# Shares stored across a block boundary, the last relative stores on two queues, and four result banks in the second experts

## The diff under test

The wait for the stored shares moves from the end of block e0 to SyncE's stream in f0, ahead of the first read; the turned shares are kept in the buffer of the logits. In a1, for sequence 63 alone, ScalarE issues four of the eight stores, and in the slots from 64 on SyncE's read stands after its stores. In f1 the results have four banks in place of two.

```diff
@@ expert_scores @@
-            by_expert, turned = sb("by_expert", [P, NE, B]), sb("turned", [P, NE * B])
+            by_expert, turned = sb("by_expert", [P, NE, B]), logits[:, :, :].rearrange("q j c -> q (j c)")
...
-                    sp.dma_start(rows, turned[:, :].rearrange("r (c t) -> r c t", t=P)).then_inc(stored, 16)
-                    sp.wait_ge(stored, 16)
+                    sp.dma_start(rows, turned.rearrange("r (c t) -> r c t", t=P)).then_inc(stored, 16)
@@ scored_experts, SyncE @@
                 by_group = s_dram.rearrange("e (g t q) -> g e t q", t=GB, q=P)
+                sp.wait_ge(stored, 16)
@@ experts @@
-        y_ps = ps("y", 2)
+        YB = 4
+        y_ps = ps("y", YB)
...
-                        wait(pe, x_ready, NE * g + e - 1)
+                        wait(pe, x_ready, NE * g + e + 1 - YB)
...
-                        own, dst = slice(P * t, P * (t + 1)), y_ps[e % 2][:, D * t:D * (t + 1)]
+                        own, dst = slice(P * t, P * (t + 1)), y_ps[e % YB][:, D * t:D * (t + 1)]
...
-                            out=x_all[:, n, :], in0=y_ps[e % 2][:, D * t:D * (t + 1)], scalar=scores[:, n, e, :],
+                            out=x_all[:, n, :], in0=y_ps[e % YB][:, D * t:D * (t + 1)], scalar=scores[:, n, e, :],
@@ relative_attention @@
+        def late(n):
+            return isinstance(n, int) and n >= B
+        def by_scalar(n):
+            return isinstance(n, int) and n == B - 1
@@ relative_attention, SyncE @@
                 def write_relative(n, p, half):
-                    if inside(n, 0, B):
+                    if inside(n, 0, B) and not (half == 1 and by_scalar(n)):
...
                 def slot(n, p):
                     o = 1 - p
-                    read_relative(n - 2, p)
+                    if not late(n):
+                        read_relative(n - 2, p)
                     write_relative(n - 1, o, 0)
                     read_queries(n + 2, p)
                     write_relative(n - 1, o, 1)
+                    if late(n):
+                        read_relative(n - 2, p)
                     write_queries(n + 3, o)
@@ relative_attention, ScalarE @@
+                def write_relative(n, p):
+                    if inside(n, 0, B) and by_scalar(n):
+                        act.wait_ge(rel_copied, 4 * n + 4)
+                        for c in range(QC // 2, QC):
+                            act.dma_start(r_written[p][c], rel_all[p][c:P:QC, :, HD * c:HD * (c + 1)]
+                                          ).then_inc(r_out[p], 16)
...
                     copy_rows(n - 1)
+                    write_relative(n - 1, o)
                     exp(n, 3)
```

More of the change, by code:

```diff
@@ L948, in _, with expert_scores @@
                     tanh(s)
-def expert_scores(nc, name, B, io, logits, actor, scores, gate, ident, s_dram=None, loads=(), loads_in=None):
+def expert_scores(nc, name, B, io, logits, actor, scores, gate, ident, s_dram=None, stored=None, loads=(), loads_in=None):
     with ExitStack() as ctx:
@@ L974, in expert_scores @@
         if s_dram is not None:
-            by_expert, turned = sb("by_expert", [P, NE, B]), sb("turned", [P, NE * B])
+            by_expert, turned = sb("by_expert", [P, NE, B]), logits[:, :, :].rearrange("q j c -> q (j c)")
             turn_ps = ctx.enter_context(nc.psum_tensor(f"{name}_turn_ps", [P, NE * B], F32))
-            scores_ready, turn_ready, turn_copied, stored = sem("scores_ready"), sem("turn"), sem("copied"), sem("stored")
+            scores_ready, turn_ready, turn_copied = sem("scores_ready"), sem("turn"), sem("copied")
         def by_token(t):
@@ L1009, in _ @@
                     act.wait_ge(turn_ready, 1)
-                    nc.scalar.activation(turned[:, :], turn_ps[:, :], ACT.Copy).then_inc(turn_copied, 1)
+                    nc.scalar.activation(turned, turn_ps[:, :], ACT.Copy).then_inc(turn_copied, 1)
             @block.tensor
@@ L1109, in _, with scored_experts @@
                                             ALU.mult).then_inc(step, 1)
-def scored_experts(nc, name, B, x_high, x_low, x_all, s_dram, w_in, w_down, stats, tables, staged, staged_in):
+def scored_experts(nc, name, B, x_high, x_low, x_all, s_dram, stored, w_in, w_down, stats, tables, staged, staged_in):
     G, M, RING, LAG, BANKS = B // GB, M0, 7, 4, 3
@@ L1995, in flamingo_kernel @@
             s_dram = nc.dram_tensor("expert_shares", [NE, B * P], F32).ap()
+            stored = layer.enter_context(nc.semaphore("shares_stored"))
             with ExitStack() as early:
@@ L2004, in flamingo_kernel @@
             staged = [layer.enter_context(nc.sbuf_tensor(f"staged{k}", list(t.shape), F32)) for k, t in enumerate(table_in)]
-            expert_scores(nc, "e0", B, io, logits, actor, scores, gates[:, 1:2], ident, s_dram,
+            expert_scores(nc, "e0", B, io, logits, actor, scores, gates[:, 1:2], ident, s_dram, stored,
                           list(zip(staged, table_in)), tables_in)
-            scored_experts(nc, "f0", B, x_high, x_low, x_all, s_dram, [w_gate, w_up], w_down, stats, tables, staged,
+            scored_experts(nc, "f0", B, x_high, x_low, x_all, s_dram, stored, [w_gate, w_up], w_down, stats, tables, staged,
                            tables_in)
```

## What the kernel has to compute

```python
# layer 0: experts with a share for every token (0 where an expert isn't chosen)
    for e in range(E):                                   # E = 8, I = 336
        g = jnp.einsum('bsh,ih->bsi', hidden_states, gate_w[e])
        u = jnp.einsum('bsh,ih->bsi', hidden_states, up_w[e])
        y = jnp.einsum('bsi,hi->bsh', jax.nn.silu(g) * u, down_w[e])
        out = out + scores[..., e:e + 1] * y
# layer 1: attention with relative values (16 heads of 8)
        out = jnp.einsum('bhqk,bhkd->bhqd', attn, v)
        out = out + jnp.einsum('bhqk,qkd->bhqd', attn, rel_v)
# layer 1: experts, top 2 of 8, H = 256
        h = jnp.einsum('td,edh->teh', xt, W1)
        h = jnp.square(jax.nn.relu(h))
        y = jnp.einsum('teh,ehd->ted', h, W2)
        out = jnp.einsum('te,ted->td', combine, y)
```

## Baseline

| what | value |
|---|---|
| median of 3 runs | 2166.19 us (2165.21 to 2171.11) |
| the profiled execution | 2167.3 us, its span 2165.3 us |
| TensorE matmul | 2034.1 us busy, 94% of the span |
| VectorE | 1895.2 us busy, 88% |
| ScalarE | 1579.7 us busy, 73% |
| GpSimd | 1573.0 us busy, 73% |
| mean granted TensorE clock | 0.971 |
| f0 begins on TensorE | at 525.39 us of the span |
| a1 ends, by the last statistics on VectorE | at 1766.98 us |
| f1 begins on TensorE | at 1814.57 us |

### Its profile

The page is one execution under the profiler, slowest core; times in us unless marked ns, Lnnn a source line. Parts: engine busy times, 40 slices in busy tenths (PEclk is TensorE's granted clock), DMA queues, the critical chain, the costliest instruction groups (busy, mean ns, idle before and its releaser), DMA issues. The chain is left out here.

```text
span 2165.3 us, 82956 instructions
## 1 busy us (share of the span) xinstructions
PE 2034.1 (94%) x28380; PEld 1569.5 (72%) x28380; DVE 1895.2 (88%) x4324; ACT 1579.7 (73%) x3515; POOL 1573.0 (73%) x1456
## 2 busy tenths in 40 slices
PE   3999999977999999999999799999999957999999
PEld 2788888854666666666666699999999944666666
DVE  6899999986888888888888689999999968888888
ACT  3788888875555555555655678888888856888887
POOL 1577777642666666666666799999999933888887
PEclk9999999987999999999999899999999978999999
DMA  5000000002322222222220355555555520000000
GB/s 179 16 7 6 7 6 6 7 2 65 110 86 86 78 82 88 78 82 89 79 78 30 63 83 89 84 89 86 89 87 87 82 59 1 15 10 15 10 15 15
DMA packets 476587, 121.41 MB, mean 56 GB/s; under 512 B 431895, under 2 KB 446871, under 8 KB 475876
## 3 DMA queue, kind: packets, MB, share of 16 engines
q1 hardware_dynamic: 476228, 120.41, 24.8%
q10 hardware_dynamic: 288, 0.07, 0.0%
HBM read 106.51 MB, written 13.89 MB: 56 GB/s over the span
## 5 line engine op out<-in xcount | busy, mean ns | idle before, releaser
L1286 POOL TENSOR_TENSOR f_low<-f_hidden,f_high 128x512 f16<-128x512 f32 x336 | 442.6, 1323 | 217.1 <-ACT f_high L1218 215.3
L1244 DVE TENSOR_TENSOR f_hidden<-f_hidden,f_share 128x512 f32<-128x512 f32 x336 | 372.4, 1109 | 0.0
L1433 POOL TENSOR_TENSOR f_low<-f_hidden,f_high 128x512 f16<-128x512 f32 x256 | 297.0, 1161 | 74.6 <-ACT f_high L1376 74.0
L1224 ACT ACTIVATE f_act_out<-f_gate 128x512 f32<-128x512 f32 x336 | 200.5, 597 | 192.6 <-PE f_gate L1188 192.5
L1267 DVE SCALAR_TENSOR_TENSOR f_hidden<-f_up,f_act_out 128x512 f32<-128x512 f32 x336 | 229.6, 684 | 83.6 <-PE f_up L1188 52.1
L1218 ACT ACTIVATE f_high<-f_hidden 128x512 f16<-128x512 f32 x336 | 210.4, 626 | 72.8 <-DVE f_hidden L1244 71.5
L1198 PE MATMUL f_y<-w_high,f_high 128*128 128x128 f16 x1344 | 242.5, 219 | 2.2 <-POOL f_low L1286 2.2
L1198 PE MATMUL f_y<-w_low,f_high 128*128 128x128 f16 x1344 | 242.4, 219 | 0.0
L1198 PE MATMUL f_y<-w_high,f_low 128*128 128x128 f16 x1344 | 242.4, 219 | 0.0
L1810 POOL TENSOR_TENSOR a_q_head_high<-a_q_t_high,a_head_mask 128x2048 f16<-128x2048 f16 x64 | 232.9, 3640 | 7.2 <-DVE a_q_t_low L1860 3.2
L1810 POOL TENSOR_TENSOR a_q_head_low<-a_q_t_low,a_head_mask 128x2048 f16<-128x2048 f16 x64 | 233.0, 3640 | 0.0
(11 more groups left out here) (279 smaller groups left out, 8173.7 us busy)
## 6 DMA issues: line engine op xcount, KB each, us to landing
f_share<-expert_shares SPq DMA_DIRECT2D x128, 256.0 KB, 3.2
a_q_pos<-queries SPq DMA_DIRECT2D x64, 512.0 KB
f_share<-expert_shares SPq DMA_DIRECT2D x128, 128.0 KB, 2.9
relative_values<-a_rel_all SPq DMA_DIRECT2D x512, 8.0 KB
f_share<-expert_shares SPq DMA_DIRECT2D x128, 32.0 KB, 1.8
queries<-a_q_parts SPq DMA_DIRECT2D x64, 64.0 KB, 3.2
a_rel<-relative_values SPq DMA_DIRECT2D x64, 64.0 KB, 2.1
out_x<-x_all SPq DMA_DIRECT2D x16, 256.0 KB, 2.0
```

What stands on the lines that cost most here:

```text
L1224: nc.scalar.activation(act_out[m % RING][:, :], gate_ps[m % BANKS][:, :], ACT.Silu, scale=1.0 / WSCALE).then_inc(act_ready, 1)
L1244: nc.vector.tensor_tensor(hidden[r][:, :], hidden[r][:, :], share[k][:, :, :].rearrange("p t q -> p (t q)"), ALU.mult).then_inc(scaled, 1)
L1286: nc.gpsimd.tensor_tensor(low[r][:, :], hidden[r][:, :], high[r][:, :], ALU.subtract).then_inc(low_ready, 1)
L1433: nc.gpsimd.tensor_tensor(low[k][:, :], hidden[k][:, :], high[k][:, :], ALU.subtract).then_inc(low_ready, 1)
```

## A guess before measuring

TensorE was taken as the limit inside the experts and always full, so gains come at seams: 1.9 + 3.4 + 0.3 = 5.6 us, from 2166.2 to 2160.6 us, range 2158.6 to 2163.6.

## On the chip

About level: a run takes 0.47% less time than it did.

| | before | after |
|---|---|---|
| median of 9 runs each | 2169.22 us (2165.21 to 2171.54) | 2158.57 us (2157.06 to 2162.28) |
| ratio, 95% interval | | 0.9953 (0.9944 to 0.9962) |
| span of the profiled execution | 2165.3 us | 2156.8 us |
| f0's first matmul | 525.39 | 523.66 |
| VectorE adds the last result of f0, start | 1190.54 | 1190.63 |

The kernel became faster by 0.47%, 10.2 us by the ratio (8.2 to 12.1). The median of before is that of nine runs here; that of the first three was 2166.19 us. The two spans differ by 8.5 us. The moments in the table split that: up to f1's first matmul only 2.0 us had been won, and 6.5 us came inside f1. The page of the profile says little of it: TensorE's matmul rows are busy 94% of the span in both.

The account below looks back on a forecast made before the run.

Parts of the forecast that it names:

- Within 0.3%: Whole kernel: a gain inside the bound of 0.3% (6.5 us), called most likely, chance 0.66.
- over 0.3%: Whole kernel: faster by more than the bound of 0.3% (6.5 us), chance 0.30.
- the term put smallest: Second experts (f1): TensorE waits for a bank once, 0.6 us; two more banks give 0.3 us, nothing in steady state.
- The shares (1.9 us): Seam before the first experts (f0): moving the wait for the stored shares past the block boundary gains 1.9 us.
- The first step: Start of f0: TensorE starts about 1.9 us earlier, at 523.5 in place of 525.39; SyncE's first read stays hidden.
- the step that the early start is kept: First experts (f0): the start about 1.9 us earlier counts whole, as 1.9 us, in the summed gain.
- The end of the attention (3.4 us): End of a1: SyncE and ScalarE issue four stores each, last read at about 1758.2; gain 3.4 us to the statistics.
- is still done before that of 63 needs the engines: End of a1: the read of sequence 62 slips 0.7 us to 1755.5, yet 62 finishes before 63 needs the engines.
- The rival to the forecast: At f0's start or the changed seam: clock low 22 us longer, losing 11 us, 2171.6 us; slower given 0.04.

## Afterwards

### Why the prediction was partly right

The forecast was 5.6 us (2160.6 us, range 2158.6 to 2163.6), made of 1.9 us for the shares stored past the block boundary, 3.4 us for the last stores of the second attention and 0.3 us for the four result banks of the second experts. Measured were 2158.57 us and a ratio of 0.9953, 10.2 us: right in direction, short by almost half. That the median lies on the very edge of the range is luck: the range stands for a gain of 2.6 to 7.6 us from the 2166.19 us of three runs, and nine runs of the kernel before gave 2169.22 us. The gain itself, 8.2 to 12.1 us, lies outside. "Within 0.3%" was given 0.66 and "over 0.3%" 0.30, and it was 0.47%.

**The main cause was the term put smallest.** The prediction said that TensorE waits for a result bank (the piece of PSUM that holds one expert's result until VectorE has added it) just once in the second experts, 0.6 us, and that two more banks give 0.3 us and "nothing in the steady state". That step failed. Four banks gave about 6 us: each of the 16 groups of tokens took 21.48 us with two banks and 21.08 us with four, the first a little more in either. With the four banks alone the kernel took 0.9963 of before's time (0.9952 to 0.9975) and the groups 21.08 us. With the whole change and two banks again the groups took 21.48 us, and the kernel 2168.77 us against 2162.48 us for the whole change. In the first pair of traces the stage went from 350.7 to 344.2 us, 6.5 us: 5.8 us of it from the first of the sixteen stores of the output to the last, and 0.7 us ahead of them, in the first group (29.7 and 29.0 us). Of this 0.7 us some 0.3 is the banks': with four banks alone that stretch took 29.4 us. The rest goes with TensorE's clock, which was at the lower of its levels, 1.2 GHz, for 4.8 us of the first group before, 4.7 us with four banks alone, and 3.3 us after.

**What the wait was.** An expert has two tiles, and VectorE makes one product of hidden activations for each (0.69 us); behind every second product it made the four additions of an earlier expert (1.12 us). They ended just before TensorE's next weight load, which had waited for them: at 1989.17 us in one group, with the load at 1989.22 and its matmul 0.15 us late. VectorE had paused ahead of the product at that place, for 0.49 us. With two banks as before, but the additions made ahead of the product, they ended 0.9 to 1.2 us before that load in place of 0.05 to 0.12, the groups took 21.08 us and the kernel 0.9959 of before's time (0.9944 to 0.9973). So it was the lateness of the additions; four banks hide it and don't cure it.

**Why the rows didn't show it.** The prediction used the waits of the matmuls, 0.6 us in one wait. The record of a projection's matmul lasts 0.38 us where the next starts 0.21 us after it, so a pause of 0.16 us falls inside the record of the one before. The weight loads are short (0.10 us), and in the same trace they waited 33.9 us in 105 waits for VectorE's additions in this stage. Their busy time carried it too: over 21.48 us of the stage, matmuls were busy 21.40 us before and 21.48 after, weight loads 14.91 and 15.70 us. These are the same stretch of before and after, by engine (us, then busy time and count of PE, PEld, DVE, ACT, POOL; the clock; DMA):

```profile
1900.00:1921.48 21.48, 21.40 (x242) 14.91 (x240) 18.57 (x49) 17.86 (x34) 18.57 (x17) 1.00 0.04 13
```

```profile
1900.00:1921.48 21.48, 21.48 (x247) 15.70 (x245) 18.67 (x49) 18.28 (x34) 18.94 (x17) 1.00 0.03 12
```

The Trainium skill, on the page Perfetto Trace Analysis (section Identifying the Most-Contended Engine), says that the matmuls' busy share is no good measure of how close TensorE is to its limit, and names the weight loads' busy share as one of two to use in its place. The trace agrees: the matmuls' share moved by 0.4% of the stretch, the weight loads' by 3.7%. The reason that the page gives, that pipelined instructions look smaller in a trace, isn't what hid the pause here, where a record of 0.38 us ran over it. The weight loads' share isn't exact either: the pace of the groups rose by 1.9% only.

**The shares (1.9 us).** The first step, that TensorE starts earlier once the wait is put off, was right: its idle time before the first experts fell by 1.93 us, from 3.44 to 1.51 us, its first matmul there came 1.73 us earlier, and the reads of the shares stayed hidden (VectorE never idled ahead of the products with them). What failed in this trace is the step that the early start is kept: nothing of it was left at the start of the stage's last addition (1190.54 us before, 1190.63 after). The granted clock shows where it went. It stayed at the lower level for 5.4 us after the first matmul of the stage in place of 3.7, so the first result was added 52.1 us after the first matmul in place of 51.2. At the stage's end it fell to the lower level before the last addition, which came 36.2 us after that of the group before, in place of 35.4. These are the last microseconds of the stage before and after, with the columns as above:

```profile
1187.00:1191.00 4.00, 1.69 (x24) 1.35 (x24) 0.65 (x2) 0.86 (x2) 2.27 (x2) 1.00 0.02 4
```

```profile
1187.00:1191.00 4.00, 2.74 (x24) 2.48 (x24) 0.37 (x1) 0.16 (x1) 1.90 (x2) 0.61 0.01 4
```

Together that costs 1.7 us. It isn't a price of storing past the boundary: with that part alone the stage showed 3.9 us, 51.3 us and 35.4 us, and the kernel with only the attention's stores changed, which comes later in the program, showed 5.6 us, 52.1 us and 36.1 us. Of eight traces four had the late rise and the early fall (the whole change twice, the whole change with two banks, the attention part alone), four neither. The four are just the kernels that hold the attention's changed stores, though these run only later. Whether that is chance or the change's doing isn't shown.

**The end of the attention (3.4 us).** The change lets ScalarE issue half of the last sequence's eight stores of relative values, and puts the reads of the last two sequences behind SyncE's stores. The last read was issued at 1758.36 us against 1758.2 forecast, and that near hit is luck, as two misses cancel. SyncE issued its last store up to 1757.02 us, not 1755.5: the stores of the sequence before began 1.1 us later than in the kernel before (1748.55 against 1747.41), one of them took 1.11 us, and they ended at 1754.37. The wait behind the last store was then 1.3 us, where 2.3 had been reckoned. What failed is the step that the sequence before the last "is still done before that of 63 needs the engines" (63 is the last). Its read slipped from 1754.85 to 1757.07 us, not to 1755.5, and the last one then stood behind it. This is TensorE's turn of each of the last two sequences in the kernel after (idle before it, and what ended it):

```profile
1760.27 0.47 PE L1680 MATMUL a_mix<-ident,a_mixed 128*128 128x128 f32 x1 [6.30 <-POOL a_mixed L1846]
1762.51 0.45 PE L1680 MATMUL a_mix<-ident,a_mixed 128*128 128x128 f32 x1 [0.47 <-DVE x_all L1938]
```

The second waits for the first one's addition to x, on the bank that both use. From the last read's issue to the last statistics it took 6.3 us after and 5.0 before, 1.2 us of the gain lost. The stage ended 2.1 us earlier. From ScalarE's last copy of relative values to the last statistics it took 11.9 us in three traces with the changed stores and 10.6 in the fourth, that of the kernel with nothing else changed, against 13.7 to 14.7 us in four traces without them. That is 2.5 us less on average, so the term of 3.4 us was too large.

**The rival to the forecast**, TensorE's clock at its lower level for 22 us longer at one of the seams, didn't come; the clock around the first experts did move, by 1.7 us of work.

### What to carry to other kernels

Where TensorE looks full, read the waits of its weight loads beside those of its matmuls, and compare the period of a group with the sum of its tiles: 0.39 us a group, hidden in pipelined records, was the largest loss that the change took away. Before adding banks, look whether the engine that empties them does other work first; moving the additions ahead of one product gave the same 21.08 us with half the banks. Where the seam between two stages is one chain, check that what is put off, here the read of the sequence before the last, doesn't become the chain itself.

### What the hardware showed that was not expected

- TensorE's clock rose 3.5 to 5.6 us after the first matmul of the first experts over eight traces, although the work up to there was the same in all but the seam. Each microsecond of that above 3.5 us cost about half a microsecond at the first result (51.15 us at 3.5, 52.1 us at 5.4).
- Two queues that store at once can slow one another a little. SyncE's stores took 0.61 us each alone. In the kernel after, those issued beside ScalarE's took 0.83, 0.61 and 0.65 us and ScalarE's own 0.62 to 0.65 us; in the second trace of the same kernel SyncE's took 0.61 us there as well.
- The fifth of the eight stores of a sequence, the first behind SyncE's read of the queries, mostly took longer to issue: over 1.05 us in place of 0.61 in 56 to 61 of the 64 sequences, over the eight traces. At the end of the stage, where no such read is left, one of 1.1 to 1.5 us still fell among the last stores of the sequence before the last in four of the eight traces (1.11 us at 1752.39 in the kernel after). What causes either wasn't tried.
